# Preparing the four-bit weights in the second routed stage instead of in the first four-bit stage

**Profiler page.** One profiled execution on the slowest core, in us unless ns is written; L12 is line 12 of the kernel. 1 busy time (PEld: TensorE's weight loads), 2 busy tenths in 40 slices (PEclk: granted clock), 3 DMA queues, 4 the chain that ended last, 5 costly groups with the idle time before them and its releaser, 6 DMA issues. The chain is left out here.

```text
span 3124.9 us, 48939 instructions
## 1 busy us (share of the span) xinstructions
PE 2774.9 (89%) x16752; PEld 2331.8 (75%) x16752; DVE 2182.8 (70%) x4083; ACT 1797.3 (58%) x3498; POOL 1578.2 (51%) x1445
## 2 busy tenths in 40 slices
PE   7999987399997999993899686899999999996998
PEld 6898876266665898883889575677777777776888
DVE  6533446388885633358887696788888888887886
ACT  4444444177774444443555353788888888884554
POOL 3211148399995411141332398576676676672332
PEclk9999999699998999996999898899999999998999
DMA  5357525644441136622000287322222222201000
GB/s 184 135 207 289 180 73 166 198 100 96 95 96 64 48 139 226 238 81 83 1 0 1 96 303 301 112 65 72 72 72 72 68 66 71 72 25 56 14 20 21
DMA packets 274179, 334.15 MB, mean 107 GB/s; under 512 B 157479, under 2 KB 201767, under 8 KB 267047
## 3 DMA queue, kind: packets, MB, share of 16 engines
q1 hardware_dynamic: 262438, 236.10, 24.9%
q0 software_dynamic: 11520, 95.24, 8.3%
HBM read 215.51 MB, written 115.74 MB: 106 GB/s over the span
## 5 line engine op out<-in xcount | busy, mean ns | idle before, releaser
L152 PE MATMUL psum<-rounded 128*128 128x512 f32 (+3 forms) x1728 | 623.1, 361 | 96.9 <-DVE x L1676 32.7
L2236 POOL TENSOR_TENSOR plain<-plain 128x512 f32<-128x512 f32 x512 | 516.6, 1041 | 250.1 <-DVE plain L2289 250.1
L153 PE MATMUL psum<-rounded 128*128 128x512 f32 (+3 forms) x1728 | 605.4, 350 | 0.0
L154 PE MATMUL psum<-rounded 128*128 128x512 f32 (+3 forms) x1728 | 604.9, 350 | 0.0
L566 DVE TENSOR_TENSOR rounded<-plain,rounded 128x512 fp32r<-128x512 f32 x272 | 187.8, 691 | 381.4 <-ACT rounded L383 374.7
L2252 ACT ACTIVATE plain<-psum,plain 128x512 f32<-128x512 f32 x512 | 353.8, 691 | 166.3 <-DVE plain L2279 165.9
L2279 DVE TENSOR_REDUCE plain<-psum 128x1 f32<-128x512 f32 x512 | 351.5, 687 | 139.3 <-PE psum L2330 126.6
L152 PEld LDWEIGHTS psum<-rounded 128*128 128x128 f32 (+1 forms) x1728 | 337.1, 195 | 137.4 <-issue 68.7
L1363 POOL TENSOR_TENSOR plain<-plain 128x256 f32<-128x256 f32 (+1 forms) x132 | 157.9, 1211 | 404.3 <-DVE plain L1580 377.3
L154 PEld LDWEIGHTS psum<-rounded 128*128 128x128 f32 (+1 forms) x1728 | 335.3, 194 | 33.7
L153 PEld LDWEIGHTS psum<-rounded 128*128 128x128 f32 (+1 forms) x1728 | 336.8, 195 | 22.4
(11 more groups left out here) (218 smaller groups left out, 5983.0 us busy)
## 6 DMA issues: line engine op xcount, KB each, us to landing
rounded<-qk_d SPq DMA_DIRECT2D x640, 64.0 KB, 2.0
qk_d<-rounded SPq DMA_DIRECT2D x40, 1024.0 KB, 4.6
rounded<-qk_d SPq DMA_DIRECT2D x256, 128.0 KB, 2.6
qk_d<-rounded SPq DMA_DIRECT2D x64, 256.0 KB
y_sorted<-plain SPq DMA_DIRECT2D x19, 512.0 KB, 3.9
plain<-x_sorted SPq DMA_DIRECT2D x18, 512.0 KB, 11.4
v_d<-rounded SPq DMA_DIRECT2D x32, 256.0 KB, 5.3
rounded<-v_d SPq DMA_DIRECT2D x64, 128.0 KB, 2.5
```

What stands on the lines that cost most here:

```text
L152: nc.tensor.matmul(out_, w_hi, v_hi, start=start, stop=False)
L153: nc.tensor.matmul(out_, w_hi, v_lo, start=False, stop=False)
L154: return nc.tensor.matmul(out_, w_lo, v_hi, start=False, stop=stop)
L2236: nc.gpsimd.tensor_tensor(pr, pr, A.r_sum[:, at:at + 1].to_broadcast([P, SEQ]), ALU.mult).then_inc(S["norm"], 1)
```

**Old kernel.**

| what | value |
|---|---|
| median of 3 runs | 3136.15 us (3127.5 to 3137.19) |
| the profiled execution's own time | 3126.86 us |
| its span | 3124.9 us, 48939 instructions |
| PE busy | 2774.9 us (89%) |
| PEld busy | 2331.8 us (75%) |
| DVE busy | 2182.8 us (70%) |
| ACT busy | 1797.3 us (58%) |
| POOL busy | 1578.2 us (51%) |

**Computes.**

```python
def fp4_quant_dequant(x):                       # blocks of 16 along the last dim
    xb = x.reshape(shape[:-1] + (shape[-1] // BLOCK, BLOCK))
    scale = jnp.maximum(jnp.max(jnp.abs(xb), axis=-1, keepdims=True) / 6.0, 1e-12)
    xn = xb / scale
    idx = jnp.searchsorted(_MID, jnp.abs(xn))
    return (_GRID[idx] * jnp.sign(xn) * scale).reshape(shape)

def fp4_linear(x, w):
    return jnp.einsum('bsk,nk->bsn', fp4_quant_dequant(x), fp4_quant_dequant(w))

def _L1_ffn_ref(x, w_gate, w_up, w_down):       # w_gate, w_up 704x256, w_down 256x704
    h = jax.nn.silu(fp4_linear(x, w_gate)) * fp4_linear(x, w_up)
    return fp4_linear(h, w_down)

# x is (8, 512, 256)
x = x + 0.5 * _L0_ffn_ref(layernorm(x), ...)    # routed: one of two experts a token, and a shared one
x = x + _L0_attn_ref(layernorm(x), ...)
x = x + 0.5 * _L0_ffn_ref(layernorm(x), ...)    # the second routed stage, same weights
x = x + 0.5 * _L1_ffn_ref(layernorm(x), w_gate, w_up, w_down)   # four-bit
x = x + _L1_attn_ref(layernorm(x), ...)
x = x + 0.5 * _L1_ffn_ref(layernorm(x), w_gate, w_up, w_down)   # four-bit, same weights
```

**Change tried.** The three matrices (gate, up, down) are loaded, scaled, rounded, multiplied back, turned and split during the second routed stage, in steps 38 to 96 of its 136. They use free room of its arena (`raw`, `tails`), where the results are gathered later, and PSUM bank 7; the split parts are made in 11 chunks, two buffers deep, and stored to DRAM from ScalarE's queue. Both four-bit stages load them at their start, and the first one loses its own preparation on all engines.

```diff
@@ -154,6 +154,13 @@
...
+        def blocks(ap):
+            return ap.rearrange("p (n c) -> p n c", c=BLK)
+
+        def dequantise(engine, out_, z, back):
+            wide = back.unsqueeze(2).to_broadcast([z.shape[0], z.shape[1] // BLK, BLK])
+            return engine.tensor_tensor(blocks(out_), blocks(z), wide, ALU.mult)
...
+            fp_raw, fp_size = raw[:, 0, :], raw[:, 1, :]
+            fp_parts = fp_size.rearrange("p (c h n) -> p c h n", c=2, h=2).bitcast(F32R)
+            quarter = tails.rearrange("p e n -> p (e n)")[:, 0:4 * WB].rearrange("p (i n) -> p i n", i=4)
+            fp_amax, fp_scale, fp_inv, fp_back = quarter[:, 0], quarter[:, 1], quarter[:, 2], quarter[:, 3]
...
+            fp_ps = psum[:, 7, :]
-                    "slot0 slot1 slot2 empty up0 up1 down0 down1 st0 st1 back0 back1 back2 back3 x_new")
+                    "slot0 slot1 slot2 empty up0 up1 down0 down1 st0 st1 back0 back1 back2 back3 x_new "
+                    "fp_raw fp_q fp_abs fp_v fp_ps fp_hi fp_lo fp_st0 fp_st1")
...
+        F_AT = (38, 58, 79)
+        F_TURN = tuple((at + 8 + 3 * j, 4 * m + j) for m, at in enumerate(F_AT) for j in range((4, 4, 3)[m]))
+        F_POOL = {1: 0, 2: 1, 5: 2}
+        F_SIZE = ((RW, INTER // RW * D), (RW, INTER // RW * D), (P, 2 * INTER))
+        w_gate_up = [nc.dram_tensor(f"w_gate_up{i}", (P, KD * 2 * INTER), F32).ap() for i in range(2)]
+        w_down4 = [nc.dram_tensor(f"w_down4_{i}", (P, len(KI) * D), F32).ap() for i in range(2)]
+
+        def fp_matrix(m, of):
+            rows, n = F_SIZE[m]
+            return of[0:rows, 0:n]
+
+        def fp_chunk(c):
+            return (P, CH) if c < 8 else (KI[2 * (c - 8)][1], 2 * D)
+
+        def fp_source(m):
+            wg, wu, wd = ffn1
+            return (wg.rearrange("(t p) d -> p t d", p=RW), wu.rearrange("(t p) d -> p t d", p=RW),
+                    wd.rearrange("(t p) n -> p t n", p=P))[m]
+
+        def fp_target(c, lo):
+            if c < 8:
+                at = c // 2 % 2 * 2 * INTER + c // 4 * INTER + c % 2 * CH
+                return w_gate_up[lo][:, at:at + CH]
+            rows, n = fp_chunk(c)
+            return w_down4[lo][0:rows, 2 * (c - 8) * D:2 * (c - 8) * D + n]
+
+        def fp_load(queue, S, m):
+            queue.dma_start(fp_matrix(m, Routed.fp_raw).rearrange("p (t n) -> p t n", n=D if m < 2 else INTER), fp_source(m)
+                            ).then_inc(S["fp_raw"], 16)
+
...
                 sp.dma_start(R_.shared[:, pair:].bitcast(F32), w_shared[:, pair:]).then_inc(S["w_load2"], 16)
+                fp_load(sp, S, 0)
...
+            def four_bit(g):
+                if g - 2 in F_AT:
+                    m = F_AT.index(g - 2)
+                    act.wait_ge(S["fp_q"], 6 * m + 4)
+                    if m:
+                        act.wait_ge(S["fp_st0"], 64 * m)
+                        act.wait_ge(S["fp_st1"], 64 * m)
+                    nc.scalar.activation(fp_matrix(m, R_.fp_size), fp_matrix(m, R_.fp_raw), ACT.Abs, scale=STEP
+                                         ).then_inc(S["fp_abs"], 1)
+                for at, c in F_TURN:
+                    rows, n = fp_chunk(c)
+                    if g == at + 1:
+                        act.wait_ge(S["fp_ps"], c + 1)
+                        if c >= 2:
+                            act.wait_ge(S[f"fp_st{c % 2}"], 32 * (c // 2))
+                        nc.scalar.activation(R_.fp_parts[0:rows, c % 2, 0, 0:n], R_.fp_ps[0:rows, 0:n], ACT.Copy
+                                             ).then_inc(S["fp_hi"], 1)
+                        if c in (3, 7):
+                            fp_load(nc.scalar, S, c // 4 + 1)
+                    if g == at + 3:
+                        act.wait_ge(S["fp_lo"], c + 1)
+                        for lo in range(2):
+                            nc.scalar.dma_start(fp_target(c, lo), R_.fp_parts[0:rows, c % 2, lo, 0:n].bitcast(F32)
+                                                ).then_inc(S[f"fp_st{c % 2}"], 16)
+
...
                                          bias=bias[:, s:s + 1]).then_inc(S["h_hi"], 1)
+                    if again:
+                        four_bit(g)
                     if s == 6 and n + 1 < NUNIT:
                         xT_hi(n + 1)
 
...
                 clear()
             for r in range(NROUTED):
                 weights(r)
+                if again and r in F_POOL:
+                    m = F_POOL[r]
+                    w = fp_matrix(m, R_.fp_raw)
+                    pool.wait_ge(S["fp_q"], 6 * (m + 1))
+                    dequantise(nc.gpsimd, w, w, R_.fp_back[0:w.shape[0], 0:w.shape[1] // BLK]).then_inc(S["fp_v"], 1)
             ln_gpsimd(pool, S, NBATCH)
             ln_gpsimd(pool, S, NBATCH + 1)
             half = NROUTED - 1
             pool.wait_ge(S["st0"], 16 * (half // 2))
             pool.wait_ge(S["st1"], 16 * (half // 2))
-            if not again:
+            if again:
+                pool.wait_ge(S["fp_st0"], 32 * 6)
+                pool.wait_ge(S["fp_st1"], 32 * 5)
+            else:
                 pool.wait_ge(S["cleared"], 16)
             gather(range(NBATCH // 2))
             pool.wait_ge(S["st0"], 16 * (half // 2 + 1))
...
+
+            def four_bit(g):
+                for m, at in enumerate(F_AT):
+                    w, size = fp_matrix(m, R_.fp_raw), fp_matrix(m, R_.fp_size)
+                    rows, n = w.shape
+                    amax, scale, inv, back = (v[0:rows, 0:n // BLK] for v in (R_.fp_amax, R_.fp_scale, R_.fp_inv, R_.fp_back))
+                    if g == at:
+                        dve.wait_ge(S["fp_raw"], 16 * (m + 1))
+                        nc.vector.tensor_reduce(amax, blocks(w), AX.X, ALU.max, apply_absolute_value=True
+                                                ).then_inc(S["fp_q"], 1)
+                    if g == at + 1:
+                        dve.wait_ge(S["fp_q"], 6 * m + 1)
+                        nc.vector.tensor_scalar(scale, amax, 1.0 / 6.0, 1e-12, ALU.mult, ALU.max).then_inc(S["fp_q"], 1)
+                        dve.wait_ge(S["fp_q"], 6 * m + 2)
+                        nc.vector.reciprocal(inv, scale).then_inc(S["fp_q"], 1)
+                        nc.vector.tensor_scalar(back, scale, -STEP, None, ALU.mult)
+                        dve.wait_ge(S["fp_q"], 6 * m + 3)
+                        wide = inv.unsqueeze(2).to_broadcast([rows, n // BLK, BLK])
+                        nc.vector.scalar_tensor_tensor(blocks(w), blocks(w), (1.0 - 2.0 ** -22) / STEP, wide, ALU.mult,
+                                                       ALU.mult).then_inc(S["fp_q"], 1)
+                    if g == at + 3:
+                        dve.wait_ge(S["fp_abs"], m + 1)
+                        nc.vector.scalar_tensor_tensor(w, size, 1.5, w, ALU.max, ALU.add).then_inc(S["fp_q"], 1)
+                    if g == at + 4:
+                        dve.wait_ge(S["fp_q"], 6 * m + 5)
+                        nc.vector.scalar_tensor_tensor(w, size, 1.5, w, ALU.max, ALU.subtract).then_inc(S["fp_q"], 1)
+                for at, c in F_TURN:
+                    if g == at + 2:
+                        rows, n = fp_chunk(c)
+                        hi, lo = (R_.fp_parts[0:rows, c % 2, i, 0:n] for i in range(2))
+                        dve.wait_ge(S["fp_hi"], c + 1)
+                        nc.vector.tensor_tensor(lo, R_.fp_ps[0:rows, 0:n], hi.bitcast(F32), ALU.subtract
+                                                ).then_inc(S["fp_lo"], 1)
...
                 if s == 7 and n + 1 < NUNIT:
                     xT_lo(n + 1)
+                if again:
+                    four_bit(g)
             h_lo(HJ * NUNIT - 1)
             y_out(NUNIT - 1)
 
...
+            def four_bit(c):
+                m = c // 4
+                pe.wait_ge(S["fp_v"], m + 1)
+                pe.wait_ge(S["fp_lo"], c)
+                if m < 2:
+                    raw = R_.fp_raw.rearrange("p (t d) -> p t d", d=D)
+                    k, half = c // 2 % 2, c % 2
+                    for t in range(CH // RW):
+                        last = nc.tensor.transpose(R_.fp_ps[:, t * RW:(t + 1) * RW],
+                                                   raw[0:RW, half * CH // RW + t, k * P:(k + 1) * P], ident[0:RW, 0:RW])
+                else:
+                    for i in range(2):
+                        at, k = KI[2 * (c - 8) + i]
+                        for r in range(2):
+                            last = nc.tensor.transpose(R_.fp_ps[0:k, i * D + r * P:i * D + (r + 1) * P],
+                                                       R_.fp_raw[:, r * INTER + at:r * INTER + at + k], ident[:, :])
+                last.then_inc(S["fp_ps"], 1)
+
...
                     layer1(g)
                 if g >= LAG:
                     layer2(g - LAG)
+                if again and g in dict(F_TURN):
+                    four_bit(dict(F_TURN)[g])
                 if n < NUNIT:
                     if g - 4 in NORM:
                         rank(NORM.index(g - 4))
...
```

(88 more changed lines are left out.)

**After the run.** Faster: a run takes 1.0% less time than it did.

The changed kernel took 3101.44 us (median of 4 runs, 3100.16 to 3104.77) against 3136.47 us for the kernel before, run beside it (median of 4, 3127.5 to 3137.19): a ratio of 0.9896, 95% interval 0.9877 to 0.9916. Taken again later with other runs of the kernel before, it was 3105.56 us against 3133.61 us, a ratio of 0.9918 (0.9901 to 0.9934). The profiled execution took 3104.77 us, with a span of 3102.6 us.

What follows compares the result with a forecast made beforehand. Weight preparation was taken to bound the first four-bit stage's start, and TensorE the second routed stage. Removal, transposes and stalls summed to -41.2 + 4 + 3 = -34 us, forecasting 3102 us, range 3092 to 3114 us.

Steps and rivals of the forecast that it cites:

- The removal: First four-bit stage's start: without its weight preparation it becomes like the second's, removing 41.2 us on the path setting the end.
- The turns: Second routed stage: TensorE gets 44 weight transposes, 8.04 us at granted clock 0.55, about 4 us at full clock.
- The loads and stores have hundreds of us: Second routed stage: the moved weights' loads and stores have hundreds of us available, so no cost was added for them.
- Three us of stalls from bursts: Second routed stage: VectorE passes exceed a step's slack before a result TensorE awaits, adding some 3 us, estimated from idle share.
- The sum: First four-bit and second routed stages together: -41.2 + 4 + 3 = -34 us, giving 3102 us.
- The way to a slower kernel: Second routed stage: VectorE bursts and GpSimd's multiply delay splits, TensorE pays 48.23 us, ending at 3147 us; chance of slower 0.02.

**Why the prediction's time held, and which of its steps did not.**

**The main cause.** The change made the kernel faster because the first four-bit stage no longer waits at its start for the quantising, turning and splitting of its weights: the way to its first product fell from 59.40 to 17.14 us and the stage from 331.93 to 291.54 us. With the preparation left out of the kernel altogether, and other weights of the same size loaded in its place, the stage took 292.45 us and the kernel 3088.18 us, 43.4 us less than the kernel before beside it: the gain is the removal from this stage, and the preparation costs time where it was put. Of the 40.4 us gained, the second routed stage, which TensorE fills, gave 13.3 us back.

**The removal: held.** It was taken as the difference of the two four-bit stages' starts, 41.2 us, because the last stage already loaded its weights; 40.4 us were measured over the stage. The start alone gained 42.3 us, and the 32 tiles behind it took 1.9 us more (270.38 us instead of 268.51 from the first product to the next stage). The prediction had TensorE do nothing but the turns in the old start; it was busy for 14.60 us there and the turns were 8.04, since the last microseconds hold products of the first tile. The removal doesn't hang on that.

**The turns: held.** They were priced at about 4 us, half of the 8.04 us that they took at the low clock. Step by step (a step is an eighth of a unit of 512 tokens, 2.8 us), the turns of the three matrices put the stage back by 1.1, 1.3 and 1.3 us, 3.8 us together, at a granted clock of 1.00.

**"The loads and stores have hundreds of us": failed.** The prediction put them at nothing for that reason. That holds for the stores, for which ScalarE waited 3.1 us and TensorE showed no wait, but not for the first two loads. All three matrices pass through one buffer, so the up weights' load can't begin before the last chunk of the gate weights is turned, two steps ahead of their first reading, and it shared the 16 DMA engines with the experts' weights. From its issue to its first reading it took 12.7 us. VectorE stood 6.75 us for it, TensorE 4.33 us behind VectorE, and then ran 5.25 us at a granted clock of 0.50: 7.1 us lost in all. With the quantising of this matrix three steps later the wait was gone, the loss at that place 1.6 us and the stage 431.50 us instead of 437.20; with its load issued two steps later, VectorE's wait grew to 14.3 us, the loss at that place to 13.7 us, and the kernel to 3111.44 us, against 3105.56 us beside it. So the late load is shown as the cause of the wait; that the experts' weights made it slow is read from their share of the DMA engines, 59.1%, and no run changed them. The gate weights' load, put behind the shared weights at the start of the stage, made TensorE wait 1.4 us for those; issued at a later step, it left no such wait, and the stage took 435.24 us.

**Three us of stalls from bursts: held for the bursts, and too small for all stalls.** With the up weights quantised later, so that no load was late, VectorE's and GpSimd's bursts cost 1.2, 1.6 and 0.5 us at the three matrices, about the 3 us that were estimated from the idle share. In the changed kernel all that the second routed stage lost beside the turns was 13.3 - 3.8 = 9.5 us, within rounding 1.4 us at the first load, 1.1 us at the bursts over the gate weights and 7.1 us at the second load, which hides the bursts behind it.

**The sum.** Predicted -41.2 + 4 + 3 = -34 us; the second routed and the first four-bit stage show -40.4 + 13.3 = -27.1 us. The predicted saving is 7 us larger than that of the two stages, and the loads are the term that was missed. That the measured 3101.44 us lies beside the forecast 3102 us is in part luck: the times differ by 35.0 us there, and by 28.1 us in a second measurement (3105.56 against 3133.61 us). The 8 us between 27.1 and 35.0 us stand in no traced stage. Both times lie in the forecast range.

**The way to a slower kernel: did not come.** It had TensorE pay all of the 48.23 us that VectorE was busy; TensorE's second layer waits for a split only two steps after the first layer, and a burst of one pass a step fitted into that but for the 3 us above. With the preparation left out the second routed stage was 11.7 us shorter and not 48.

**What to carry to other kernels.**

Where a later stage loads the stored result of work that an earlier one does itself, it shows what the work costs: its start is what the earlier start would be without it. Where such work moves into a stage that one engine fills, price that engine's share, and then look at each wait that the moved work puts into a queue shared with the engine's suppliers: a wait for a load stops everything behind it in that queue. A load into a reused buffer is free no earlier than the buffer's last reader, so count the steps from there to its first reader, and what else the DMA engines carry in them. Here two steps were too few for 704 KB by 6.75 us, and three left no wait, or 0.8 us where the load before had been put off.

**What the runs showed of the hardware that was not expected.**

GpSimd's multiply over 88x2048 elements held up VectorE's splits, which have two inputs in SBUF. VectorE's timeline while it ran (1143.90 to 1147.97 us) in the changed kernel:

```profile
1143.74 0.68 DVE L645 TENSOR_TENSOR rounded<-plain,rounded 128x512 fp32r<-128x512 f32 x1
1145.42 3.71 DVE L645 TENSOR_TENSOR rounded<-plain,rounded 128x512 fp32r<-128x512 f32 x2 [1.00 <-ACT rounded L452]
```

Two splits took 3.71 us, which end to end take 1.28 elsewhere in the stage. The same was seen at the other two matrices, where one split took 2.80 and 3.04 us instead of 0.69 while GpSimd multiplied. The Trainium skill, page "SBUF — State Buffer", section "Who interferes with whom", says that a VectorE instruction with two SBUF inputs contends with a GpSimd instruction that reads SBUF, and that issue order decides which of them blocks; the trace agrees: GpSimd's began first, and some 2.4 us were lost here. TensorE didn't wait for it.

The wait of TensorE in the first attention stage for the first q and k that come back from DRAM was 38.3 us in the trace of the kernel before, 41.1 and 42.8 us in two traces of the changed kernel, and 45.2 (up weights quantised later), 40.5 (first load moved), 40.4 (no preparation) and 45.0 us (second load issued later) in the others, with no changed instruction there. The projections and attention ahead of the second routed stage took from 540.9 to 549.8 us, longest where that wait was. Differences of that size can hide a saving of 5.7 us in one stage, as where the up weights were quantised later and the time fell by 1.0 us; that they did so there is not shown, as each kernel was traced once or twice. The two traces of one program differ by 1.7 us; whether the rest goes with the program or with the run stays open.
